# Reordering the placing stage of a graph kernel: SyncE's transfers, ScalarE's factor and records, VectorE's picks

## The edit

SyncE: behind the store of one half's `wide` (`widened`) comes the load (`widen`) of the other half instead of the same half. VectorE: a turn picks and makes positions first, then makes the ranks and one-hots of the next turn; before, ranks and one-hots of the next turn came ahead of the pick, and the positions of a turn came in the one behind it. ScalarE: `factor` moves out of `records` to the head of a turn, and `records` of a turn moves to the end of the one behind it. The operations and their number are the same.

```diff
-                with sp.Fori(0, LAST) as i:
-                    for s in range(2):
-                        rows(i + 1, s)
-                        widened(i, s)
-                        widen(i + 1, s)
-                for s in range(2):
-                    widened(LAST, s)
-                    widen(LAST + 1, s)
-                for s in range(2):
-                    widened(LAST + 1, s)
+                rows(1, 0)
+                widened(0, 0)
+                rows(1, 1)
+                widened(0, 1)
+                widen(1, 0)
+                with sp.Fori(1, LAST) as i:
+                    rows(i + 1, 0)
+                    widened(i, 0)
+                    widen(i, 1)
+                    rows(i + 1, 1)
+                    widened(i, 1)
+                    widen(i + 1, 0)
...
-                def turn(i, s, first=False):
-                    ranks(i + s, 1 - s)
-                    if not first:
-                        positions(i + s - 1, 1 - s)
-                    hots(i + s, 1 - s)
+                def turn(i, s, ahead=True):
                     pick(i, s)
+                    positions(i, s)
+                    if ahead:
+                        ranks(i + s, 1 - s)
+                        hots(i + s, 1 - s)
...
-                    factor(i, s)
                     act.activation(rec[:, s, :, C:EXT], recs[:, ds(i * 4 + s * (ET // 2), 4), :], ACT.Copy
                                    ).then_inc(rec_ready[s], 1)
...
-                with act.Fori(0, LAST) as i:
-                    for s in range(2):
-                        high(1 - s, i + s)
-                        rows(i + s, 1 - s)
-                        low(1 - s, i + s)
-                        records(i, s)
+                def turn(i, s, before):
+                    factor(i, s)
+                    high(1 - s, i + s)
+                    rows(i + s, 1 - s)
+                    low(1 - s, i + s)
+                    if before:
+                        records(*before)
+                turn(0, 0, None)
+                turn(0, 1, (0, 0))
+                with act.Fori(1, LAST) as i:
+                    turn(i, 0, (i - 1, 1))
+                    turn(i, 1, (i, 0))
...
```

More of the change, by code:

```diff
@@ L744, in _ @@
                     widen(0, s)
-                with sp.Fori(0, LAST) as i:
-                    for s in range(2):
-                        rows(i + 1, s)
-                        widened(i, s)
-                        widen(i + 1, s)
-                for s in range(2):
-                    widened(LAST, s)
-                    widen(LAST + 1, s)
-                for s in range(2):
-                    widened(LAST + 1, s)
+                rows(1, 0)
[10 more added lines that the diff above has]
+                    widen(i + 1, 0)
+                widened(LAST, 0)
+                widen(LAST, 1)
+                widened(LAST, 1)
+                widen(LAST + 1, 0)
+                widened(LAST + 1, 0)
+                widen(LAST + 1, 1)
+                widened(LAST + 1, 1)
                 sp.wait_ge(nd_ready, 1)
@@ L820, in _ @@
                 hots(0, 0)
-                turn(0, 0, first=True)
-                turn(0, 1)
-                with dve.Fori(1, LAST) as i:
+                with dve.Fori(0, LAST) as i:
                     for s in range(2):
@@ L826, in _ @@
                 turn(LAST, 0)
-                positions(LAST, 0)
-                pick(LAST, 1)
-                positions(LAST, 1)
+                turn(LAST, 1, ahead=False)
             @block.tensor
@@ L908, in _ @@
                 low(0, 0)
-                with act.Fori(0, LAST) as i:
-                    for s in range(2):
-                        high(1 - s, i + s)
-                        rows(i + s, 1 - s)
-                        low(1 - s, i + s)
-                        records(i, s)
-                high(1, LAST)
-                rows(LAST, 1)
-                low(1, LAST)
+                def turn(i, s, before):
[10 more added lines that the diff above has]
+                    turn(i, 1, (i, 0))
+                turn(LAST, 0, (LAST - 1, 1))
                 records(LAST, 0)
+                factor(LAST, 1)
                 high(0, LAST + 1)
```

## The program it belongs to

```python
edge_index = jnp.stack([src, dst])
# L0: h = relu(concat(x[tgt], x[src] - x[tgt]) @ W + b); max over the edges of a target
x = _layernorm(x + _L0_gnn_ref(x, L0_gnn_W, L0_gnn_b, edge_index), axis=-1)
# L1: result = coeffs[0]*x, then five times
#     tx = segment_sum(norm[:, None] * tx[col], row); result += coeffs[k] * tx
x = _layernorm(x + _L1_gnn_ref(x, edge_index, L1_gnn_W1, L1_gnn_b1, L1_gnn_W2, L1_gnn_b2), axis=-1)
```

## The kernel as it stood

| | |
|---|---|
| time, median of 3 runs | 4547.09 us (4540.17 to 4559.43) |
| profiled execution | 4537.17 us, span 4535.5 us |
| VectorE busy | 2751.6 us (61%) |
| GpSimd busy | 2411.9 us (53%) |
| TensorE busy | 2111.1 us (47%) |
| ScalarE busy | 2007.2 us (44%) |
| mean granted TensorE clock | 0.69 of full speed |

### Profiler output for the unedited kernel

One profiled execution on the slowest core, in us unless ns is written; L12 is line 12 of the kernel. 1 busy time (PEld: TensorE's weight loads), 2 busy tenths in 40 slices (PEclk: granted clock), 3 DMA queues, 4 the chain that ended last, 5 costly groups with the idle time before them and its releaser, 6 DMA issues. The chain is left out here.

```text
span 4535.5 us, 68756 instructions
## 1 busy us (share of the span) xinstructions
PE 2111.1 (47%) x9855; PEld 1284.6 (28%) x9855; DVE 2751.6 (61%) x12754; ACT 2007.2 (44%) x5043; POOL 2411.9 (53%) x2499
## 2 busy tenths in 40 slices
PE   6885654777777455555555555522232233000000
PEld 4664443444444233333333323211111111000000
DVE  7877788877777455556555555553454566444443
ACT  6886664556556333334333333331444530333332
POOL 5664442555555555555555545535555566555555
PEclk9998787899989767676666667655555555555555
DMA  3202331555555434444444444444464653111111
GB/s 108 76 19 72 84 84 47 150 162 160 158 161 159 114 91 103 103 101 105 103 101 103 105 98 104 95 103 114 133 160 131 169 140 86 55 54 51 59 54 44
DMA packets 691005, 466.71 MB, mean 103 GB/s; under 512 B 364761, under 2 KB 576928, under 8 KB 690845
## 3 DMA queue, kind: packets, MB, share of 16 engines
q1 hardware_dynamic: 582260, 321.43, 25.7%
q0 software_dynamic: 83200, 91.59, 9.7%
q10 hardware_dynamic: 25510, 53.37, 3.8%
HBM read 270.97 MB, written 197.86 MB: 103 GB/s over the span
## 5 line engine op out<-in xcount | busy, mean ns | idle before, releaser
L1092 POOL DMA_INDIRECT nd_M<-nd,at_M x400 | 384.9, 962 | 556.1 <-issue 534.9
L940 POOL DMA_INDIRECT rec<-rec_sb,pos x392 | 390.4, 996 | 335.2 <-issue 319.4
L1525 POOL DMA_INDIRECT rows_H<-tab,at_H x416 | 397.0, 954 | 311.8 <-issue 234.2
L1730 POOL DMA_INDIRECT out_x<-res_L,to_L x392 | 382.3, 975 | 292.9 <-ACT res_L L1753 178.9
L1546 ACT ACTIVATE node_H<-node_H,mean,M2n 125x64 f32<-125x64 f32 x800 | 284.9, 428 | 389.0 <-issue 260.4
L1097 POOL DMA_INDIRECT pair_M<-x_ext,at_M x400 | 380.9, 952 | 121.9 <-issue 121.9
L858 PE MATMUL gps<-table,hiT 125*128 125x400 bf16 x1568 | 340.8, 366 | 183.0 <-DVE picked L792 134.7
L1638 PE MATMUL zT_H<-ident,z_H 128*64 128x128 f32 x488 | 148.3, 407 | 501.6 <-issue 446.2
L1185 ACT ACTIVATE xT_M<-zT_M 66x512 f32<-66x512 f32 x100 | 59.2, 592 | 560.6 <-remote 428.5
L1747 ACT ACTIVATE std_L<-M_L,coef 128x2 f32<-128x2 f32 x196 | 57.9, 295 | 554.4 <-DVE M_L L1802 490.9
L1154 PE MATMUL sums<-given_M,ends_M 128*4 128x256 f32 x196 | 75.7, 476 | 473.2 <-ACT given_M L1208 448.0
(11 more groups left out here) (295 smaller groups left out, 6936.4 us busy)
## 6 DMA issues: line engine op xcount, KB each, us to landing
tab<-given_M SPq DMA_DIRECT2D x98, 384.0 KB
hibc_f<-dst_hi_rows SPq DMA_DIRECT2D x98, 256.0 KB
hibc<-hi_rows SPq DMA_DIRECT2D x98, 256.0 KB
srcbc<-src_rows SPq DMA_DIRECT2D x98, 256.0 KB
tab<-given_M SPq DMA_DIRECT2D x98, 256.0 KB
own<-given_M SPq DMA_DIRECT2D x98, 256.0 KB
own_L<-own SPq DMA_DIRECT2D x196, 128.0 KB
x_ext<-wide SPq DMA_DIRECT2D x100, 231.0 KB
```

What stands on the lines that cost most here:

```text
L940: pool.indirect_dma_start(out=d.rec, out_offset=bass.IndirectOffsetOnAxis(ap=pos[:, s, j:j + 1], axis=0), in_=rec[:, s, j, :], in_offset=N ...
L1092: pool.indirect_dma_start(out=nd[:, s, j, :], out_offset=None, in_=d.nd, in_offset=bass.IndirectOffsetOnAxis(ap=at[:, s, j, 0:1], axis=0), ...
L1525: pool.indirect_dma_start(out=rows[:, s, j, :], out_offset=None, in_=gather, in_offset=bass.IndirectOffsetOnAxis(ap=at[:, s, j:j + 1], axi ...
L1730: pool.indirect_dma_start(out=d.out, out_offset=bass.IndirectOffsetOnAxis(ap=to[:, s, j:j + 1], axis=0), in_=res[:, s, j, :], in_offset=No ...
```

## A guess before measuring

VectorE was to bound the placing stage at 6.3 us a turn instead of 7.32; 98 turns times 1.0 us, about 100 us less (at most 145), put the kernel at 4448 us, range 4405 to 4500.

## Timing with the edit

Run time went up by 0.67%.

The kernel became slower by a little: 4570.96 us against 4537.48 us, medians of 12 executions each, a ratio of 1.0067 (95% interval 1.0048 to 1.0086). The profiled execution took 4574.49 us, its span is 4572.8 us. The loss lies in the placing stage.

The account below looks back on a forecast made before the run.

Parts of the forecast that it names:

- The stage is set by SyncE's order, with the store's landing of 4.78 us in the loop: Placing stage: SyncE stands until the wide store lands, 4.78 us, in the loop setting 7.32 us a turn; the change removes it.
- VectorE bounds the turn once SyncE's stop is gone: Placing stage after the change: VectorE's ranks, hots and picks, 5.84 us without a gap, bound a turn, estimated at 6.3 us.
- The estimate: Placing stage: 6.3 us a turn, from VectorE's 5.84 us plus back-to-back position waits and ScalarE's stand for the load.
- ScalarE stands for the wide load before it refreshes the table: ScalarE's turn in the placing stage: a wait counted within the estimated 6.3 us a turn, without a size of its own.
- The way to the slower side: Wide load heading ScalarE's turn takes over: 6.5 us transfers plus 1.2 us, 7.7 us a turn, 4584 us; slower chance 0.05.

## Looking back

### Why the prediction was wrong

The prediction was 4448 us, about 2% less; measured were 4570.96 us, 0.7% more. The main cause: the change has two parts that gain together and one that takes more. SyncE's and VectorE's new orders together, with ScalarE's of before, make the stage 56.7 us shorter (717.2 to 660.5 us; the kernel 0.9903 of before). ScalarE's new order, put on top of them, makes it 96.2 us longer (660.5 to 756.7 us). What is left is 39.5 us more in the stage, and the kernel at 1.0067. These stage figures come from single profiled executions on different chips; the kernel's own medians moved by 47 us where the stage moved by 56.7 us, and by 33 us where it moved by 39.5 us.

Why ScalarE's order costs so much is in two holds, each of which alone takes away the whole gain:

1. **The factor at the head.** ScalarE runs in order, and the factor (a column of the tile `wide`, 0.2 us of work) waits for the wide load, SyncE's load of x into that tile, which goes out behind the broadcasts and the store of the same turn and was 4.3 us under way (issued at 1112.65, factor at 1116.93). ScalarE stood 3.4 us a turn for it, and with it the table's copy, the look-up that TensorE makes from it and VectorE's picks stood too. With the records back in their own turn and only the factor left at the head, the stage took 734.1 us and the kernel 1.0039 of before, 73.6 us and 1.4% above the one with ScalarE undone. Between these two kernels only the place of the factor differs. VectorE's picks stood 0.75 us a turn there, and its turn is as much longer (7.49 against 6.74 us).
2. **The records a turn late.** GpSimd's scatter waits for them; it took 4.9 us to issue and landed 4.0 us after that, and the position of two turns later may not be written before. VectorE stood 1.3 us a turn there, ahead of the ranks that free the next broadcast. With the factor freed of the load and the records still late, the stage took 718.6 us and the kernel 1.0033 of before, 58.1 us and 1.3% above the one with ScalarE undone. In that kernel the factor also stood at another place, and VectorE stood 0.5 us a turn for the scatter and 0.3 us for the look-up, so not all of the 58.1 us is shown to be the records'.

The holds do not add (73.6 and 58.1 us alone, 96.2 us together). As far as the trace tells, each hides behind the other: VectorE's 7.72 us a turn are about the 6.4 us it needs (6.74 less its 0.3 of waiting) and 1.3 us of waiting for a scatter which the stand for the load had itself made late.

Point by point:

- *The stage is set by SyncE's order, with the store's landing of 4.78 us in the loop.* The distances in the trace of before fit, but taking it out alone bought nothing: with SyncE's new order alone the kernel stood at 0.9992 of before. The common turn became shorter (median distance of two broadcasts 6.8 us instead of 7.4), and single turns of 13 to 16 us took that back. SyncE then stood 65.0 us of 600 us for the factor, instead of 21.7 us; in one of the long turns this was the records, and with them the factor, waiting for a scatter to land.
- *VectorE bounds the turn once SyncE's stop is gone.* Right, and shown with ScalarE's order undone: busy 139.16 of 150 us. The size was off: 6.74 us a turn, not 6.3. The estimate began at 5.84 us, a stretch between two waits; of the 0.9 us more, 0.3 us is the position's wait behind the pick, and the rest is not broken down here.
- *ScalarE stands for the wide load before it refreshes the table*, which the estimate of 6.3 us was to include. This is the step that failed. It was seen and given a few tenths; it measured 3.4 us of standing a turn, and alone it is enough to turn the gain into 1.0039. The way to the slower side that was named, the load at the head of ScalarE's turn, 4584 us, is half of what happened. That 7.7 us a turn was forecast there and 7.72 measured is luck: its sum was the bytes of a turn at the stretch's mean rate, but the DMA engines were at a share of 0.95 for 4.5 us of a turn and nearly idle for the rest, and the trace shows the scatter in the loop as well.
- *The records.* That they move a turn back was in the diff, and the prediction put it at nothing without a reason. It should have been set against the scatter's length and the two buffers it works from.

The scatter landed 4.0 us behind its last issue, with the DMA engines at a mean share of 0.96 over that time. The Trainium skill, DMA: Bandwidth & Descriptors, section "Anatomy of one DMA — SWDGE (gpsimd) path", gives a fixed cost of about 2.0 us, most of it the receipt of the write. The trace shows more than that here, under other transfers, and decides; a buffer that is freed by a landing has to be sized by the landing in its own traffic.

What stays open is what else stopped SyncE in the single turns of 13 to 16 us with its new order alone; how the 58.1 us divide between late records and the place of the factor; and what VectorE's new order is worth alone, which was not run (with SyncE's and ScalarE's new orders in place, leaving it out made the kernel 1.0141 of before, instead of 1.0067). Open too is how much of the loss goes by way of TensorE's granted clock, 0.90 with the whole change, 0.91 with only the factor at the head and 1.00 with ScalarE undone (150 us of the stage each): no run holds it alone.

### What to carry to other kernels

When a change gives several in-order engines new orders, price each move by what then stands behind it: an operation that waits for a transfer and is put at the head of an engine's turn takes everything behind it along, even if it lasts 0.2 us. An operation moved a turn back uses up a buffer's slack at its other end, here a scatter of 4.9 us of issue and 4.0 us of landing on two buffers. And where two loops are of nearly equal length, taking one wait out shows little; try the parts of a change one by one, since two of three here were worth 1% together and the third took 1.6%.

### What was not expected

In the turn read, SyncE's transfers keep the DMA engines at a share of 0.95 for 4.5 us, and the share is 0.12 to 0.18 on either side: the mean share of 0.54 looks like slack, but a transfer at the end of the burst still took 4.3 us. Undoing ScalarE's part raised the mean to 0.61, at 177 GB/s, with the same transfers.
